# Attention layer on eight cores: four small products of constants between two quarters of tile 0's q product

## The chip, the cores and the metric

The kernel runs on the 8 cores of one Trainium2 chip, the same program on each, every core with its own 512 tokens. The time is that of the slowest core, in microseconds on the device.

## The reference

It computes one block on x (4 x 1024 x 512, f32): a layer norm, attention in which the "sequence" of each token's softmax is its own 16 heads, an output projection with residual, then a layer norm and a product with a binarised weight, with residual.

```python
q = (x @ Wq.T + bq).reshape(B, S, H, D)      # H=16, D=32; k and v likewise
q = _apply_rope(q, cos, sin); k = _apply_rope(k, cos, sin)
qk = einsum('bshd,bstd->bsht', q, k) / sqrt(D)     # 16 x 16 for each token
out = einsum('bsht,bstd->bshd', softmax(qk), v)
out = swapaxes(out, 1, 2).reshape(B, S, E)
x = x + out @ Wo.T + bo
bw = where(w >= 0, 1, -1) * mean(abs(w), axis=1)
x = x + layernorm(x) @ bw.T + bias
```

## The kernel before

Each core has 512 tokens in four tiles of 128. A tile is normalised (stats1, rstd1, normal1), transposed on TensorE (x_T, L734), multiplied with Wk, Wq and Wv (key, query, value), scored and attended in blocks of 32 partitions (L763, L778), projected (out_project), summed with the residual, normalised again, and multiplied with the signs of the last weight (ffn, L793 and L797). Most products run in three parts on rounded halves of both operands: high by high and low by high at L675 (by_high), high by low at L679 (by_low). ScalarE makes the high halves of the weights (split_hi, L225) and of x (xT_high, L253), VectorE the low ones (split_lo, L138, and xT_low, L498).

The q and k products of tile 0 are an exception: they run in full f32 on the weights as loaded, straight from the DMA (as_is, L698), so that TensorE has work before any split is made. Wq and Wk come in four quarters of 256 KB each, and as_is makes one product 128x512 with one quarter, an f32 product that the profile shows as two records. Each waits for its quarter's DMA and for x_raw, tile 0's transposed x that VectorE copies out (L494). k accumulates in bank b0 and q in b1. keep_warm(n) at L690 makes n products of a 128x128 matrix of constants with itself, also f32, into the first 128 columns of bank b3, which nothing reads; each shows as two L692 records. It is called twice: 11 products ahead of x_T(0) and 4 between x_T(0) and the k quarters.

The order of every engine is written out by hand, and nothing is scheduled by a program. SyncE issues the loads in the order x 0, eye, k quarter 0, x 1, k 1, q 0, q 1, k 2, constants, k 3, x 2, q 2, q 3, v 0, x 3, v 1 (L155, L158), with no waits among them. Wv comes in two halves. ScalarE's own queue issues the loads of the signs, Wo and a bias (L209, L214, L220), and the signs' load waits for q_mm, the semaphore that the last quarter of tile 0's q product raises. The split of Wv's second half, wv_hi, stands behind these issues; VectorE's wv_lo and the transposes to k_raw (L524) and q_raw (L518) follow, and behind them GpSimd's adds of biases, qT and kT (L377), and ScalarE's key diagonals (keys_diagonal, L263), which release the next high half of x.

Of the kernel before, what the change touches and what calls it, by code (L numbers as in the profile page):

```python
# [32 lines left out]
def build(nc, x, res, wq, wk, wv, wo, wf, bv, bo, fb, ident, consts, out, v_mem):  # L33
    with ExitStack() as ctx:
# [88 lines left out]
        def chunk(w, c):  # L123
            return w[:, c * E:(c + 1) * E]

        def cols(buf, c):
            return buf[:, c * P:(c + 1) * P]
# [544 lines left out]
        def _(pe):  # L672
# [17 lines left out]
            def keep_warm(n):  # L690
                for _ in range(n):
                    pe.matmul(cols(b3, 0), two_over_e[:], two_over_e[:], start=True, stop=True)  # L692

            def as_is(dst, n, c, done=None):

                pe.wait_ge(w_ld[n][c], 16)
                pe.wait_ge(x_raw_done, 1)
                last = pe.matmul(dst[:], cols(x_raw, c), chunk(stage[n], c), start=(c == 0), stop=(c == KC - 1))  # L698
                if done is not None:
                    last.then_inc(done, 1)  # L700
# [122 lines left out]
            as_is(k_ps[0], "k", 0)  # L823
            as_is(k_ps[0], "k", 1)
            as_is(q_ps[0], "q", 0)
            as_is(q_ps[0], "q", 1)
            as_is(k_ps[0], "k", 2)
            x_T(1)
# [110 lines left out]
```

## Time and profile before

| | us |
|---|---|
| median of 3 runs | 81.86 |
| the runs | 81.89, 81.86, 81.08 |
| the profiled execution | 81.22 |
| its slowest core, first to last instruction | 79.0 (core 5) |
| its fastest core | 77.4 (core 0) |
| TensorE busy on core 5 | 73.0 |

A time holds the span of the slowest core and what lies around it (2.22 us in the profiled execution). The profile's page is of core 5; rows of other cores are named as such. A record is one instruction. PE is TensorE's matrix product, DVE VectorE, ACT ScalarE, POOL GpSimd; SPq and ACTq are the queues from which SyncE and ScalarE issue DMAs. In brackets at a row's end stands how long the engine was idle before it and what ended that. The ends of TensorE's records are modelled, so the distance between starts says more than the duration of one.

### The profile page before, as it was taken

The numbers are of one execution on the slowest core, as the hardware profiler recorded it, in microseconds if no ns is written. First come the engines' busy times: TensorE is split into PE (matmuls) and PEld (weight loads), VectorE is DVE, ScalarE is ACT, GpSimd is POOL, SyncE is SP. The second block draws the span as 40 slices with busy tenths as digits, with TensorE's granted clock in tenths as the row PEclk, the third lists the DMA queues.
The fourth block names the chain that finished last, engine by engine and source line by source line (L and its number), as shares of the span: only waits on it lengthen the run. The fifth ranks groups of instructions, "written<-read, shape, count | busy, mean of one in ns | idle before, by whom it ended". The sixth has DMA issues, their size and how long they took to land.

```text
span 79.0 us, 1490 instructions; the slowest of 8 cores (77.4 to 79.0 us)
## 1 busy us (share of the span) xinstructions
PE 73.0 (92%) x544; PEld 56.3 (71%) x544; DVE 60.6 (77%) x114; ACT 45.5 (58%) x70; POOL 42.9 (54%) x40
## 2 busy tenths in 40 slices
PE   4999949999999999999999999999999999999910
PEld 4997224566878786888786878777787688788900
DVE  3654578799975992899995969997999782798660
ACT  6101259917289389759789976997339592333000
POOL 7940200023496917599994057360796492867830
PEclk9999999999999999999999999999999999999996
DMA  1848999992099979739003190824520000000455
GB/s 10 230 59 313 303 282 323 308 363 108 0 282 336 311 229 340 235 60 209 8 4 127 32 234 11 137 93 172 92 41 0 8 0 0 0 0 0 157 193 182
DMA packets 13158, 11.44 MB, mean 145 GB/s; under 512 B 8928, under 2 KB 9312, under 8 KB 12896
## 3 DMA queue, kind: packets, MB, share of 16 engines
q1 hardware_dynamic: 12000, 7.69, 34.2%
q10 hardware_dynamic: 1152, 3.67, 15.4%
q8 instruction: 4, 0.07, 0.3%
q14 instruction: 2, 0.02, 0.1%
HBM read 9.26 MB, written 2.10 MB: 144 GB/s over the span
## 4 chain that ended last, share of the span: by engine, by line
PE 64%; DMA 10%; POOL 10%; issue 4%; ACT 3%; SPq 3%; DVE 2%; ACTq 0%
PE b L675 25%; PE b L679 12%; DMA stage_q<-in_wq 10%; PE b L698 7%; PE o_ps L778 5%; PE b L797 5%; PE b L793 5%; PE t_ps L734 3%; POOL stage_q L398 3%; PE s_ps L763 2%; ACT k_diag L263 2%; POOL qT L377 2%; POOL kT L377 2%; POOL stage_q L403 2%; SPq L155 1%
## 5 line engine op out<-in xcount | busy, mean ns | idle before, releaser
L263 ACT ACTIVATE k_diag<-kT 32x512 f32<-32x512 f32 x16 | 10.1, 629 | 3.0 <-POOL kT L377 2.9
L263 ACT ACTIVATE p_diag<-probT 32x512 f32<-32x512 f32 x16 | 10.1, 628 | 2.9 <-DVE probT L571 2.8
L377 POOL TENSOR_TENSOR kT<-k_raw,small 128x512 f32<-128x512 f32 x4 | 6.3, 1583 | 7.8 <-DVE k_raw L524 7.8
L363 POOL TENSOR_TENSOR stat<-stat,minus_half 128x1 f32<-128x1 f32 x4 | 3.5, 874 | 11.9 <-DVE stat L470 11.9
L420 POOL TENSOR_TENSOR x_res<-x_in,fb_row 128x512 f32<-128x512 f32 x4 | 5.1, 1285 | 6.8 <-DVE x_in L576 6.8
L675 PE MATMUL b<-wo_hi,oT 128*128 128x512 f32 x32 | 8.4, 404 | 0.0
L675 PE MATMUL b<-wv_hi,xT 128*128 128x512 f32 x32 | 8.1, 395 | 0.0
L377 POOL TENSOR_TENSOR qT<-q_raw,small 128x512 f32<-128x512 f32 x4 | 6.3, 1587 | 2.8 <-DVE q_raw L518 2.8
L692 PE MATMUL b<-two_over_e 128*128 128x128 f32 x30 | 6.1, 387 | 1.1 <-DVE two_over_e L588 1.1
L675 PEld LDWEIGHTS b<-wv_hi,xT 128*128 128x128 f32 x32 | 6.0, 187 | 1.5
L675 PEld LDWEIGHTS b<-wo_hi,oT 128*128 128x128 f32 x32 | 5.8, 188 | 1.6 <-issue 0.4
L675 PE MATMUL b<-wq_hi,xT 128*128 128x512 f32 x24 | 6.8, 420 | 0.0
L675 PE MATMUL b<-wk_hi,xT 128*128 128x512 f32 x24 | 6.8, 418 | 0.0
L692 PEld LDWEIGHTS b<-two_over_e 128*128 128x128 f32 x30 | 5.7, 294 | 1.1 <-DVE two_over_e L588 1.1
L465 DVE BATCH_NORM_STATS2 stat<-x_in 128x6 f32<-128x512 f32 x8 | 5.4, 681 | 1.1 <-DMA x_in<-in_x 1.0
L675 PEld LDWEIGHTS b<-wk_hi,xT 128*128 128x128 f32 x24 | 4.4, 188 | 2.0 <-issue 1.2
L675 PEld LDWEIGHTS b<-wq_hi,xT 128*128 128x128 f32 x24 | 4.4, 188 | 1.7 <-issue 0.9
L288 ACT ACTIVATE yT<-t_ps 128x512 fp32r<-128x512 f32 x4 | 2.4, 596 | 4.9 <-PE t_ps L734 4.9
L734 PEld LDWEIGHTS t_ps<-eye,xn 128*128 128x128 f32 x32 | 3.9, 140 | 1.8 <-issue 0.5
L414 POOL TENSOR_TENSOR x_res<-x_res,bo_row 128x512 f32<-128x512 f32 x4 | 5.1, 1290 | 0.0
L734 PE MATMUL t_ps<-eye,xn 128*128 128x128 f32 x32 | 4.9, 274 | 0.2 <-DVE xn L483 0.2
L698 PE MATMUL b<-stage_q,x_raw 128*128 128x512 f32 x8 | 4.0, 605 | 1.0 <-DMA stage_q<-in_wq 1.0
(81 smaller groups left out, 165.8 us busy)
## 6 DMA issues: line engine op xcount, KB each, us to landing
x_in<-in_x SPq DMA_DIRECT2D x4, 256.0 KB, 6.9
stage_k<-in_wk SPq DMA_DIRECT2D x4, 256.0 KB, 6.9
stage_q<-in_wq SPq DMA_DIRECT2D x4, 256.0 KB, 7.9
stage_v<-in_wv SPq DMA_DIRECT2D x2, 512.0 KB, 9.9
stage_q<-in_wf ACTq DMA_DIRECT2D x1, 1024.0 KB, 6.3
stage_k<-in_wo ACTq DMA_DIRECT2D x1, 1024.0 KB, 10.8
x_res<-in_res ACTq DMA_DIRECT2D x4, 256.0 KB, 5.7
v_mem<-v_b SPq DMA_DIRECT2D x4, 256.0 KB, 2.3
```

What stands on the lines that cost most here:

```text
L263: last = act.activation(dst[t % 2][quad, r * E:(r + 1) * E], src[quad, :], ACT.Copy)
L377: return pool.tensor_tensor(dst[:].rearrange("p (n h) -> p n h", h=H), src[:].rearrange("p (h n) -> p n h", h=H), small[:, at].unsqueeze(1 ...
L414: pool.tensor_tensor(x_res[t][:], x_res[t][:], bo_row[:], ALU.add).then_inc(res_done, 1)
L420: pool.tensor_tensor(x1_fb[t][:], x1[t][:], fb_row[:], ALU.add).then_inc(x1_fb_done, 1)
L465: dve.bn_stats(stat[:, BN], src).then_inc(bn_done, 1)
L675: pe.matmul(dst[:], cols(x_part, c), chunk(w, c), start=(first and c == 0), stop=False)
L679: last = pe.matmul(dst[:], cols(hi, c), chunk(w_lo[n], c), start=False, stop=(c == KC - 1))
L692: pe.matmul(cols(b3, 0), two_over_e[:], two_over_e[:], start=True, stop=True)
L698: last = pe.matmul(dst[:], cols(x_raw, c), chunk(stage[n], c), start=(c == 0), stop=(c == KC - 1))
L734: last = pe.transpose(cols(t_ps, c), cols(src, c), eye[:])
L778: last = pe.matmul(o_ps[32 * r:32 * r + 32, :].rearrange("p (j n) -> p j n", j=QD)[:, :, 32 * m:32 * m + 32], v_t[t % 2][:, pair], p_diag[ ...
L793: pe.matmul(dst[:, part], cols(yT_hi[t % 2], c), chunk(w_sign, c)[:, part], start=(c == 0), stop=False)
```

## The change

One call is added: four more products of constants, between the first and the second quarter of q of tile 0, that is between the third and the fourth of the eight quarter products.

```diff
@@ -823,6 +823,7 @@
             as_is(k_ps[0], "k", 0)
             as_is(k_ps[0], "k", 1)
             as_is(q_ps[0], "q", 0)
+            keep_warm(4)
             as_is(q_ps[0], "q", 1)
             as_is(k_ps[0], "k", 2)
             x_T(1)
```

TensorE's instructions at that place before, with the semaphores that they wait for (w?_ld are the loads of a quarter, b the banks, t_ps the bank of the transposes):

```order
4 L734 MATMUL t_ps<-eye,xn0 128x128 x3
5 L692 MATMUL b3<-two_over_e 128x128 x4
6 L698 MATMUL b0<-stage_k,x_raw 128x512 [waits x_raw_done,wk_ld0]
7 L698 MATMUL b0<-stage_k,x_raw 128x512 [waits x_raw_done,wk_ld1]
8 L698 MATMUL b1<-stage_q,x_raw 128x512 [waits x_raw_done,wq_ld0]
9 L698 MATMUL b1<-stage_q,x_raw 128x512 [waits x_raw_done,wq_ld1]
10 L698 MATMUL b0<-stage_k,x_raw 128x512 [waits x_raw_done,wk_ld2]
11 L734 MATMUL t_ps<-eye,xn1 128x128 [waits x_raw_done,xn_done1]
```

And in the changed kernel, where bank numbers are left out:

```order
5 L692 MATMUL b<-two_over_e 128x128 x4
6 L698 MATMUL b<-stage_k,x_raw 128x512 [waits x_raw_done,wk_ld0]
7 L698 MATMUL b<-stage_k,x_raw 128x512 [waits x_raw_done,wk_ld1]
8 L698 MATMUL b<-stage_q,x_raw 128x512 [waits x_raw_done,wq_ld0]
9 L692 MATMUL b<-two_over_e 128x128 x4
10 L698 MATMUL b<-stage_q,x_raw 128x512 [waits x_raw_done,wq_ld1]
11 L698 MATMUL b<-stage_k,x_raw 128x512 [waits x_raw_done,wk_ld2]
12 L734 MATMUL t_ps<-eye,xn 128x128 [waits x_raw_done,xn_done1]
```

Four instructions without a wait came between the two q quarters, and all that follows on TensorE stands behind them. The other engines' instructions are the same in both kernels.

## Rows read from the trace of the kernel before

**Rows 1.** The page: TensorE's busy time, and its granted clock in 40 slices.
```profile
PE 73.0 (92%) x544; PEld 56.3 (71%) x544; DVE 60.6 (77%) x114; ACT 45.5 (58%) x70; POOL 42.9 (54%) x40
...
PEclk9999999999999999999999999999999999999996
```

**Rows 2.** Span and granted clock of four of the cores.
```profile
core 0: 77.4 us, clock 0.994
core 1: 78.4 us, clock 1.000
...
core 5: 79.0 us, clock 0.992
core 6: 78.9 us, clock 0.990
```

**Rows 3.** Chain that ended last, core 5: start, duration, what.
```profile
3.04 7.79 DMA stage_q<-in_wq
...
10.87 2.84 PE b L698 x6
...
31.79 0.72 DVE k_raw L524
...
32.57 1.54 POOL kT L377
...
42.35 1.08 PE s_ps L763 x32
...
75.48 0.50 DVE b L585
```

**Rows 4.** Timeline of TensorE, core 5: start, duration, engine, line, operation.
```profile
6.27 0.66 PE L734 MATMUL t_ps<-eye,xn 128*128 128x128 f32 x4 [0.15 <-DVE xn L483]
...
7.80 2.05 PE L698 MATMUL b<-stage_k,x_raw 128*128 128x512 f32 x4
10.87 1.98 PE L698 MATMUL b<-stage_q,x_raw 128*128 128x512 f32 x4 [1.03 <-DMA stage_q<-in_wq]
12.70 1.02 PE L698 MATMUL b<-stage_k,x_raw 128*128 128x512 f32 x2
13.55 0.60 PE L734 MATMUL t_ps<-eye,xn 128*128 128x128 f32 x4
13.99 1.02 PE L698 MATMUL b<-stage_k,x_raw 128*128 128x512 f32 x2
14.93 1.17 PE L675 MATMUL b<-wk_hi,xT 128*128 128x512 f32 x4
...
18.65 1.02 PE L698 MATMUL b<-stage_q,x_raw 128*128 128x512 f32 x2
```

**Rows 5.** Chains of core 1 and core 7: the products of constants.
```profile
6.96 0.89 PE b L692 x8
...
1.05 5.06 PE b L692 x22
```

**Rows 6.** Timeline of ScalarE and its queue, core 5.
```profile
19.76 0.38 ACTq L209 DMA_DIRECT2D stage_q<-in_wf  x1
...
21.15 1.06 ACT L225 ACTIVATE wv_hi<-stage_v 128x1024 fp32r<-128x1024 f32 x1 [1.82 <-issue]
...
27.96 2.56 ACT L263 ACTIVATE k_diag<-kT 32x512 f32<-32x512 f32 x4 [1.56 <-POOL kT L377]
```

**Rows 7.** Timelines of core 6: ScalarE, VectorE and TensorE.
```profile
18.81 0.38 ACTq L209 DMA_DIRECT2D stage_q<-in_wf  x1
...
20.20 1.06 ACT L225 ACTIVATE wv_hi<-stage_v 128x1024 fp32r<-128x1024 f32 x1 [0.70 <-DMA stage_v<-in_wv]
...
18.83 1.23 DVE L138 TENSOR_TENSOR wv_lo<-stage_v,wv_hi 128x1024 fp32r<-128x1024 f32 x1 [0.78 <-ACT wv_hi L225]
...
21.64 1.79 DVE L138 TENSOR_TENSOR wv_lo<-stage_v,wv_hi 128x1024 fp32r<-128x1024 f32 x1
...
17.70 1.02 PE L698 MATMUL b<-stage_q,x_raw 128*128 128x512 f32 x2
...
42.28 1.08 PE L763 MATMUL s_ps<-k_diag,qT 128*32 128x128 f32 x32 [0.79 <-POOL qT L377]
```

**Rows 8.** Timeline of TensorE, core 1, at the fourth quarter of k.
```profile
13.04 1.09 PE L698 MATMUL b<-stage_k,x_raw 128*128 128x512 f32 x2
14.24 1.17 PE L675 MATMUL b<-wk_hi,xT 128*128 128x512 f32 x4
```

## The prediction

> **What bounds the kernel now.** I read the page first: TensorE is busy 92% of the span [rows 1], so time added to its queue is likely to reach the end. Then the cores: the measured time is that of the slowest, core 5 with 79.0 us, and core 6 is only 0.1 us behind it, with cores 1 and 0 at 78.4 and 77.4 [rows 2]. The profiled execution took 81.22 us, 2.22 us more than core 5's span.
>
> Then the chain of core 5 [rows 3]. It begins with the DMA of the first quarter of Wq, which lands at 10.83. From there TensorE works without a hole through the quarters of tile 0, its transposes and tile 1's products. The middle of the chain, 28 to 42 us, goes through ScalarE, VectorE and GpSimd (kT, the sums of magnitudes, qT) and comes back to TensorE at 42.35, from where it stays on TensorE until 75.5.
>
> TensorE's timeline of core 5 shows the spot of the change [rows 4]. The two quarters of k run at 7.80, then TensorE idles 1.03 us for the first quarter of Wq, and the two quarters of q run at 10.87 as one stretch of 4 records (two records make one f32 product). The new products go between the second and the third record of that stretch. That is behind the 1.03 us wait, so they can't fill it: the first of them is queued behind the product that waits. The two q quarters take 1.83 us from start to the next start at 12.70, against 1.72 for four records at 0.43 us, so the wait that they could fill, the one for the second quarter of Wq, is 0.11 us.
>
> **What the change adds.** Four products are 8 records. The same four products already run once ahead of the k quarters, and core 1's chain gives them 0.89 us for x8, or 0.111 us each [rows 5]. Before 6 us, the 22 records of the first eleven products took 5.06 us on core 7, 0.23 us each [rows 5]; at that pace eight would take 1.84 us. The two paces are a factor 2 apart, that of TensorE's two levels, 1.2 and 2.4 GHz. The page's clock row stands at its top digit from the start, also where these records are twice as far apart, so for the first slices I go by the records and not by that row. At 10.87 the records of q are 0.43 us apart, as everywhere later (the quarter at 18.65 likewise), and they come straight after the 1.03 us hole [rows 4]: the hole did not take the clock down. So I take the value of the upper level, 0.89 us. Its lower bound is 0.89 less the 0.11 of wait that it can fill, 0.78; its upper bound is 1.84.
>
> Nothing is removed or moved on another engine. The products write a column of bank b3, which nothing holds before tile 1's q product opens it anew; they wait for no semaphore and release none. What is queued behind them on TensorE is the second quarter of q, the third of k, the transposes of tile 1, and all that follows. The DMAs of the weights are issued by SyncE without a wait on TensorE, so they land when they do now.
>
> **How far the 0.89 us goes on core 5.** ScalarE, VectorE and GpSimd move along with it, because each follows TensorE. The transposes of tile 1 (13.55) release xT_high(1), and that VectorE's xT_low(1) with its row of weight splits behind it. The fourth quarter of q (18.65 plus 0.86) counts q_mm up, for which ScalarE's queue waits at L209. Its three DMA issues run from 19.76, and only then does wv_hi start at 21.15, after ScalarE sat idle for 1.82 us [rows 6]. From wv_hi(1) a row without slack goes wv_lo(1), k_raw(1), q_raw(0), qT(0), kT(1), k_diag at 27.96 [rows 6], xT(3), and k_raw at 31.79, kT at 32.57 and the scores of tile 2 at 42.35 [rows 3]. So both roads into 42.35 are late by 0.89, and behind it TensorE has no hole. Core 5 becomes 79.0 + 0.89 = 79.9 us, the time 82.1.
>
> **Cores that have cover.** On core 6 the chain is not TensorE's. There VectorE idles 0.78 us ahead of wv_lo(0) at 18.83, for the DMA of Wv, and TensorE idles 0.79 us at 42.28 for qT [rows 7]. With the change VectorE's queue is late by 0.89 but has 0.78 of cover, so 0.11 is left. ScalarE's issue at 18.81 waits for q_mm, which now comes at 17.70 + 0.86 + 0.89 = 19.45. With its three issues (1.39 us from 18.81 to wv_hi at 20.20) wv_hi starts at about 20.9, ends at 22.0, and wv_lo(1), which starts at 21.64 now, starts at about 22.1: late by 0.4. TensorE's own road has 0.79 of cover at 42.28 and is late by 0.1 there. So core 6 pays about 0.4 us and becomes 79.3. Core 1 lies between. Its fourth quarter of k starts at 13.04 and could be followed at 13.90, and the product behind it starts at 14.24 [rows 8], 0.34 after; core 5 has 0.08 in that place (14.93 less 13.99 and 0.86) [rows 4]. So 0.26 of the 0.89 is taken up, and core 1 becomes 78.4 + 0.63 = 79.0.
>
> **The sum.** By this execution, in which the slowest core was one that TensorE sets, 81.22 + 0.89 = 82.11 us. In an execution whose slowest core is of core 6's sort it is + 0.4. Before's three times are 81.08, 81.86 and 81.89, so the profiled one lies 0.64 below their median, and what made the other two slower the trace does not show: late weights ahead of the insertion (full price) or behind it, or late Wv (part of the price). I take 0.65, about the middle of 0.4 and 0.89, on the median: 81.86 + 0.65 = 82.5 us, 0.8% more.
>
> **The clock, and what the skill says.** The records show the clock rise once, between the first eleven products and the four behind the transposes [rows 5], and no later fall before the last slice [rows 1]. As they show it, products here have nothing to save. The Trainium skill (TensorE: Matmul & The Clock Gate, "What's actually happening") says that the lower rate is TensorE's default and that activity releases it, which is a reason for small products beside waits for DMA. By that rule, executions in which the weights come later than here could lose the upper level around 10 us and be saved by the change. The trace bears out the rise after the first products, and against the rest it has the hole of 1.03 us without a fall.
>
> **Rivals.**
> 1. The full price on the median. The slowest core is as a rule one whose q or k quarters came late, and each pays 0.89 to 1.0: 81.86 + 0.89 = 82.75, up to 82.9. For it: core 5 in this very execution. Against it: core 6 is only 0.1 us behind and has cover, and the maximum over eight cores goes to whichever is then last.
> 2. The clock, the other side. In slower executions a core loses the upper level at such a hole. The stretch of the six quarters behind it on core 5 (10.87 to 13.72 in the chain, 2.85 us [rows 3]) would then take twice that, 2.85 more, against 0.89 for the products. It decides as soon as more than 0.89 us of upper-level work would have run at the lower level. That core gains up to 2.0, and then one of core 6's sort sets the end: 79.3 + 2.22 = 81.5 us, or 78.9 + 2.22 = 81.1 where Wv comes late enough to cover its whole price, which is 0.9% under the median. For it: before's median is 0.64 above the profiled execution. Against it: the rows show no such fall, and a whole such stretch (2.85) would be far more than the 0.64.
> 3. The products are hidden. Late second quarters of Wq, third or fourth of Wk (as on core 1 [rows 8]), or late Wv, take them up on the slowest core: 81.86 + 0.0 to 0.3, about 82.0. For it: the covers of core 6. Against it: none of the waits behind the insertion in these rows is as long as 0.89.
> 4. The products meet the lower level. They cost 1.84 and, with the records around them at the same pace, the time is 81.86 + 1.84 = 83.7. For it: no row behind the rise of the clock.
>
> **Chances.** Forecast, part of the price paid (0.3 to 0.85): 0.42. Rival 1: 0.28. Rival 2: 0.08. Rival 3: 0.18. Rival 4: 0.04. The range runs from 81.7, which takes in most of rival 3, to 83.2, which takes in rival 1 with the spread of the runs (0.8 us between the three). A change of 1% (0.82 us) is about what a measurement of this kernel can tell from none. Forecast and rival 3 lie inside 1%, except for the upper edge of the forecast, while rival 1 and rival 4 lie above; part of rival 1, at 0.89, falls inside by the spread, and as much of the forecast falls outside. With a little more of the latter: faster 0.06, within 1% 0.54, slower 0.40.
>
> **What the new profile should show.** On TensorE's timeline eight L692 records between the two q quarters, 0.89 us from the first to the next quarter. On cores without a wait for weights, the transposes of tile 1 later by 0.8 to 0.9 relative to those of tile 0 (6.27 and 13.55 on core 5 [rows 4], of which 1.03 is the hole). TensorE's wait for qT at 42 us shorter on cores of core 6's sort. Records of q and k at 0.43 us as before. The forecast is wrong if the records ahead of or behind the products are 0.86 us apart in either kernel, if the products stand in what is a wait for the second quarter of Wq, or if the slowest cores hold their Wv wait on VectorE and their end doesn't move.

## The result, and the profile after

The changed kernel took 82.60 us (median of 22 runs, 81.84 to 86.59), the kernel before, run beside it, 82.03 us (median of 22). The ratio is 1.0086, with a 95% interval from 1.0059 to 1.0114. On 82.03 that is 0.70 us more, with 0.48 to 0.94 as its bounds. So it is slower, clear of the noise, and inside 1%. The ratios here and below leave out executions in which one die ran longer at a lower clock, and those that took over 1.5% more than the fastest of the same kernel; that is why 1.0086 is not the quotient of the two medians, 1.007.

The profiled execution took 82.47 us. The slowest core is core 7 now, and core 6 is among the fastest (span and mean granted clock):

```profile
core 6: 78.7 us, clock 0.994
core 7: 80.2 us, clock 0.990
```

TensorE's timeline on core 7, start, duration, line and operation, to be read against [rows 4]:

```profile
6.59 0.83 PE L734 MATMUL t_ps<-eye,xn 128*128 128x128 f32 x4 [0.47 <-DVE xn L483]
...
8.29 1.96 PE L698 MATMUL b<-stage_k,x_raw 128*128 128x512 f32 x4
11.23 1.13 PE L698 MATMUL b<-stage_q,x_raw 128*128 128x512 f32 x2 [0.98 <-DMA stage_q<-in_wq]
12.19 1.05 PE L692 MATMUL b<-two_over_e 128*128 128x128 f32 x8
13.08 1.02 PE L698 MATMUL b<-stage_q,x_raw 128*128 128x512 f32 x2
13.94 1.02 PE L698 MATMUL b<-stage_k,x_raw 128*128 128x512 f32 x2
14.80 0.60 PE L734 MATMUL t_ps<-eye,xn 128*128 128x128 f32 x4
```

The hole ahead of the first q quarter is still there, 0.98 us long, and the eight records follow it. From their start to the next quarter's it is 0.89 us. The slowest core of before had the first q quarter at 10.87 and the transposes of tile 1 at 13.55 [rows 4]. Here they are at 11.23 and 14.80, so of 1.25 us, 0.36 came with the DMA and 0.89 with the products.

The chain that ended last, core 7, against [rows 3]:

```profile
3.05 8.14 DMA stage_q<-in_wq
11.23 1.13 PE b L698 x2
12.36 0.89 PE b L692 x8
13.25 1.72 PE b L698 x4
...
33.05 0.72 DVE k_raw L524
33.83 1.55 POOL kT L377
...
43.58 1.08 PE s_ps L763 x32
...
76.72 0.50 DVE b L585
```

It is the chain of before with one more link. The 1.25 us of the transposes is 1.26 at k_raw, 1.23 at the scores of tile 2 and 1.24 at the last product's exit. Nothing on the way took any of it up, on the core that decides.

ScalarE and its queue on core 7, against [rows 6]:

```profile
21.01 0.38 ACTq L209 DMA_DIRECT2D stage_q<-in_wf  x1
...
22.40 1.06 ACT L225 ACTIVATE wv_hi<-stage_v 128x1024 fp32r<-128x1024 f32 x1 [1.84 <-issue]
...
29.23 2.56 ACT L263 ACTIVATE k_diag<-kT 32x512 f32<-32x512 f32 x4 [1.58 <-POOL kT L377]
```

The load of the signs went from 19.76 to 21.01, wv_hi from 21.15 to 22.40 and k_diag from 27.96 to 29.23. All three moved with TensorE, as the road through q_mm says.

The scores of tile 2 on the core of the changed kernel that waits longest for qT, core 0, against the 0.79 us of core 6 in [rows 7]:

```profile
42.00 1.08 PE L763 MATMUL s_ps<-k_diag,qT 128*32 128x128 f32 x32 [0.43 <-POOL qT L377]
```

In this execution no core has more than 0.43 us of that cover left. In before's, three cores had more: 0.79 on core 6, 0.69 on core 3 and 0.54 on core 4, and these are the three on which VectorE waited ahead of the first half's wv_lo for a high half that came late with Wv. Core 3 of before:

```profile
18.06 1.23 DVE L138 TENSOR_TENSOR wv_lo<-stage_v,wv_hi 128x1024 fp32r<-128x1024 f32 x1 [0.47 <-ACT wv_hi L225]
...
41.47 1.08 PE L763 MATMUL s_ps<-k_diag,qT 128*32 128x128 f32 x32 [0.69 <-POOL qT L377]
```

The other five cores of before wait 0.15 to 0.37 us for qT. The executions differ in when the loads land, so that the products went into this wait is read from all eight cores and not from one core in both kernels.

The spans of all cores in all executions show both the price and the cover. In the runs beside the first experiments, before's 232 core spans had their minimum at 77.3 and their median at 78.8 us, and the changed kernel's 96 had 78.2 and 79.3. The fastest core pays 0.9 us; in before's profile that is core 0, which has no hole ahead of its quarters and waits 0.17 us for qT. The middle one pays 0.5. In the 176 core spans of the 22 runs above, the changed kernel's median is 79.1, which would make it 0.3; before's spans of that set are not on record.

### The profile page after: what moved, and what is told of

Same layout as the page of the kernel before. It is cut to its first block, busy times and chain, and to the rows that moved or that the text cites. A ratio compares the mean times of both kernels' runs of the same rounds, so it can differ in the third digit from the quotient of the medians.

```text
span 80.2 us, 1506 instructions; the slowest of 8 cores (78.7 to 80.2 us)
## 1 busy us (share of the span) xinstructions
PE 74.0 (92%) x552; PEld 57.4 (72%) x552; DVE 60.6 (76%) x114; ACT 45.5 (57%) x70; POOL 42.9 (53%) x40
## 4 chain that ended last, share of the span: by engine, by line
PE 64%; DMA 10%; POOL 8%; issue 6%; ACT 3%; SPq 3%; DVE 2%; ACTq 0%
PE b L675 24%; PE b L679 12%; DMA stage_q<-in_wq 10%; PE b L698 7%; PE o_ps L778 5%; PE b L797 5%; PE b L793 5%; PE t_ps L734 3%; PE s_ps L763 2%; ACT k_diag L263 2%; POOL kT L377 2%; POOL qT L377 2%; POOL stage_q L403 2%; PE b L692 1%; SPq L155 1%
## 5 line engine op out<-in xcount | busy, mean ns | idle before, releaser
L692 PE MATMUL b<-two_over_e 128*128 128x128 f32 x38 | 7.2, 364 | 1.1 <-DVE two_over_e L588 1.1
L692 PEld LDWEIGHTS b<-two_over_e 128*128 128x128 f32 x38 | 6.8, 272 | 1.5 <-DVE two_over_e L588 1.1
```

## The experiments

All ratios are against the kernel before, run beside each. "Core spans" are of every core in every execution of that kernel.

### The change again, and twice as many products

The first was the changed kernel once more.

> The changed kernel itself, beside the next three. Theory A (each product costs TensorE 0.22 us, the slowest core passes on most of it): ratio 1.005 to 1.011, fastest core's span 0.9 us above that of before, slowest 0.4 to 0.9 above. Theory B (products cost 0.89 and give back by a clock that is lost less often): the same ratio, but mean granted clock over the cores higher than before's by 0.002 or more.

The ratio was 1.0038, interval 0.9977 to 1.0098, so this comparison was too noisy to tell the change from none, and it does not contradict 1.0086. The core spans do tell: minimum 78.2 against 77.3, median 79.3 against 78.8. Of theory B's sign, a mean granted clock higher by 0.002, the record says two things: over all executions it is 0.9967 against 0.9930, so the sign is met, but over the executions that the ratios use it is 0.9981 against 0.9967, so it is not. A small gain by the clock is not excluded by this run.

The second has eight products instead of four:

```diff
             as_is(q_ps[0], "q", 0)
+            keep_warm(8)
             as_is(q_ps[0], "q", 1)
```

> Eight products in the same place, where the change has four. Theory A: the cover (late Wv on some cores, at most 0.8 us) is used up by the first four, so the next four pay in full: +0.7 + 0.89 = 1.6 us over before, ratio 1.018 to 1.022. Theory B (the four buy clock, which is worth about 0.2 us): the second four buy nothing more and cost 0.89, also 1.6 us; but the granted clock stays at the level of four. Theory C (the +0.7 is a fixed cost of switching operands or banks between the two q quarters, not the products' own time): +0.7 to 0.9, ratio about 1.009 to 1.011.

The ratio was 1.0213, interval 1.0126 to 1.0299, about 1.75 us. The fastest core span is 79.2, 1.0 above that with four; the median is 79.9, 0.6 above four and 1.1 above before. So the price grows with the number of products, and the fixed cost (theory C) is out; between theories A and B, which expect the same ratio, this run does not decide. On the median core the second four cost less than the 0.89 of theory A, in six executions. In the profile no core waits more than 0.18 us for qT, where before's had up to 0.79 and the change's up to 0.43: eight products have used that cover up.

### Sixteen products

```diff
             as_is(q_ps[0], "q", 0)
+            keep_warm(16)
             as_is(q_ps[0], "q", 1)
```

> Sixteen products between the two q quarters. Theory A: the cover is used up, so it is longer than the kernel with eight by 8 x 0.22 = 1.78 us on the median core, and by 3.57 over before on the fastest core; ratio to before 1.040 to 1.045. Theory C' (each further product is hidden in part, as the step of the median core from four to eight, 0.6, could say): median core +1.2 over eight.

The ratio was 1.0424, interval 1.0358 to 1.0490. TensorE's timeline of core 0:

```profile
11.02 1.12 PE L698 MATMUL b<-stage_q,x_raw 128*128 128x512 f32 x2 [1.13 <-DMA stage_q<-in_wq]
11.99 3.73 PE L692 MATMUL b<-two_over_e 128*128 128x128 f32 x32
15.56 1.02 PE L698 MATMUL b<-stage_q,x_raw 128*128 128x512 f32 x2
```

32 records take 3.57 us, 0.112 each. The median core span is 81.9 us against 78.9 of before beside it, 3.0 us more, and the step from eight (1.1 over its own before) is 1.9, which is the full 1.78 within the noise. By 4, 8 and 16 products the median core pays 0.5, 1.1 and 3.0 us, while TensorE is given 0.89, 1.78 and 3.57. About 0.4 to 0.7 us is taken up once and no more, which is what a cover of fixed size does, and the medians themselves are good to 0.2 us (the change's was 79.1 and 79.3 in two sets). The fastest core span is 80.7, 3.2 over before's 77.5, somewhat under the 3.57 expected. C' is out.

### The same four where nothing waits

```diff
             pe.wait_ge(v_done, 4)
+            keep_warm(4)
             out_project(3)
```

> The kernel before with the four products at 64 us, ahead of out_project(3), where TensorE has no hole on any core until the end, instead of at 11 us. Theory A (the change's price was 0.89 of TensorE time, less than that on cores which also wait for Wv between 17 and 22 us): here no core has cover, so every core is longer by 0.89, the median core span too (in the changed kernel that rose by 0.3 to 0.5, the fastest by 0.9). Ratio 1.009 to 1.013. Rival (four products cost about 0.5 us wherever they stand, some of it hidden in TensorE's own queue): median core span +0.5, ratio 1.006.

TensorE's timeline of core 0 at the new place:

```profile
63.57 0.60 PE L734 MATMUL t_ps<-eye,xn 128*128 128x128 f32 x4
64.01 1.06 PE L692 MATMUL b<-two_over_e 128*128 128x128 f32 x8
64.82 2.10 PE L675 MATMUL b<-wo_hi,oT 128*128 128x512 f32 x8
```

The ratio was 1.0134, interval 1.0067 to 1.0201. The median core span is 79.75 against 78.9, so it rose by 0.85 us; the minimum by 0.9. In the early place the median rose by 0.5, the minimum by the same 0.9. The ratio alone would not decide, as its interval holds 1.0086 too. By the spans the products cost the same at both places, and the difference is what the cores wait for behind the early one.

### Ahead of the wait instead of behind it

```diff
+            keep_warm(4)
             as_is(q_ps[0], "q", 0)
             as_is(q_ps[0], "q", 1)
```

> The four products stand ahead of the first q quarter, so ahead of the wait for it, instead of behind it. Theory A: cores that wait there (core 5 of before by 1.03 us, cores 2 and 7 of the changed kernel by 0.77 and 0.98) hide most or all of the 0.89; the other cores pay as before. Since the slowest cores are often the waiting ones: +0.2 to +0.6 us, ratio 1.003 to 1.007, and on a core that waits the hole shrinks by 0.89. Rival (the slowest core is set by the number of products wherever they stand): ratio 1.0086 as in the changed kernel.

The ratio was 1.0012, interval 0.9957 to 1.0066. Core 1 of this kernel, and below it core 0, which has no hole:

```profile
9.18 1.12 PE L698 MATMUL b<-stage_k,x_raw 128*128 128x512 f32 x2 [0.27 <-DMA stage_k<-in_wk]
10.14 1.05 PE L692 MATMUL b<-two_over_e 128*128 128x128 f32 x8
11.98 1.98 PE L698 MATMUL b<-stage_q,x_raw 128*128 128x512 f32 x4 [0.79 <-DMA stage_q<-in_wq]
...
7.38 1.95 PE L698 MATMUL b<-stage_k,x_raw 128*128 128x512 f32 x4
9.17 1.05 PE L692 MATMUL b<-two_over_e 128*128 128x128 f32 x8
10.06 1.88 PE L698 MATMUL b<-stage_q,x_raw 128*128 128x512 f32 x4
```

On core 1 the products run while the DMA of Wq is under way, and 0.79 us of wait is left, so they cost nothing there. On core 0 they push the quarters back by 0.89. The slowest cores of this execution, 1 and 6 with 80.1 and 79.9 us, are both of the first sort. The median core span is 79.2, as with the change (79.3), since the middle core has no hole. The ratio is below the 1.003 to 1.007 expected, with an interval that reaches over it, and it is lower than the change's 1.0086; its interval reaches only just over that one's lower edge of 1.0059. But the two come from different sets of runs, and beside this one the change itself gave 1.0038 with an interval that holds 1.0012. So the rows show that the place ahead of the wait is free on a waiting core; how much of 0.6 us that is worth to the slowest core is not settled.

### Is the clock at stake?

Theory B says that such products buy clock. Two kernels take the four products ahead of the k quarters away, one putting them in the place of the change:

```diff
-            keep_warm(4)
             as_is(k_ps[0], "k", 0)
             as_is(k_ps[0], "k", 1)
             as_is(q_ps[0], "q", 0)
+            keep_warm(4)
             as_is(q_ps[0], "q", 1)
```

> The four products that stood ahead of the k quarters are taken out there and stand between the two q quarters, so their number is that of before. Theory A: ahead of the k quarters they lie in the wait for x_raw (first k quarter starts 0.15 us after their end), so taking them out there gives back at most 0.15 us, and in the new place they cost 0.7: ratio 1.006 to 1.010. Theory B (what counts for the clock is that some products run around there): the clock may be lost at 7 us, when TensorE idles for x_raw, and then the records of the quarters are 0.86 us apart instead of 0.43 and the ratio is above 1.02. Theory D (the price is of the sum of TensorE's instructions): ratio 1.000.

The ratio was 1.0067, interval 1.0005 to 1.0129. It is near the change's price though TensorE has no more instructions than before, which speaks against theory D, if narrowly. It is far from the 1.02 of theory B, though executions with one very late core are among those that the ratio leaves out. Taken out ahead of the k quarters, the products leave a wait for x_raw of the same length. On core 2, and below it on core 6:

```profile
6.03 1.11 PE L734 MATMUL t_ps<-eye,xn 128*128 128x128 f32 x4
8.02 1.95 PE L698 MATMUL b<-stage_k,x_raw 128*128 128x512 f32 x4 [0.88 <-DVE x_raw L494]
...
6.77 1.11 PE L734 MATMUL t_ps<-eye,xn 128*128 128x128 f32 x4 [0.65 <-DVE xn L483]
8.76 3.75 PE L698 MATMUL b<-stage_k,x_raw 128*128 128x512 f32 x4 [0.88 <-DVE x_raw L494]
12.30 1.91 PE L698 MATMUL b<-stage_q,x_raw 128*128 128x512 f32 x2
14.01 1.11 PE L692 MATMUL b<-two_over_e 128*128 128x128 f32 x8
```

Core 6 has the k and q records 0.86 us apart until 14 us, and spans 82.1 us. Its clock was not lost at 7 us, as theory B had it, but had not risen yet: its transposes at 6.77 take 1.11 us for four, like those of core 2, where 0.66 is the time at the upper level [rows 4], and core 2's quarters then run at the upper level while core 6's do not. Whether the four products would have brought the rise forward on core 6 this execution can't show. The other kernel has nothing in the new place:

```diff
-            keep_warm(4)
             as_is(k_ps[0], "k", 0)
```

> The four products ahead of the k quarters are left out and nothing is added. Theory A with the clock (they lie in the wait for x_raw and only keep TensorE's clock up): the fastest cores' spans as before's within 0.2 us, but more cores whose quarters run at 0.86 us for a pair of records doubled, so spans 2 us and more over the median on 5 to 15% of cores, and a mean granted clock lower by about 0.01, as in the kernel in which they were moved. Rival (it was the products between the q quarters, late, that made those cores slow): as many slow cores as before.

The ratio was 1.0028, interval 0.9982 to 1.0075, and the fastest core span is 77.8 against 77.5. TensorE on core 6, and below it on core 1:

```profile
6.58 0.66 PE L734 MATMUL t_ps<-eye,xn 128*128 128x128 f32 x4 [0.84 <-DVE xn L483]
8.11 3.42 PE L698 MATMUL b<-stage_k,x_raw 128*128 128x512 f32 x4 [0.88 <-DVE x_raw L494]
...
6.77 0.66 PE L734 MATMUL t_ps<-eye,xn 128*128 128x128 f32 x4 [1.52 <-DVE xn L483]
8.30 2.25 PE L698 MATMUL b<-stage_k,x_raw 128*128 128x512 f32 x4 [0.87 <-DVE x_raw L494]
```

The windows of core 6 in its profile (columns: stretch, length, busy time with count for each engine, granted clock, DMA share, GB/s):

```profile
7.00:8.00 1.00, 0.23 (x3) 0.00 (x0) 0.69 (x1) 0.00 (x1) 0.00 (x0) 1.00 0.85 207
8.00:9.00 1.00, 0.89 (x2) 0.30 (x2) 0.09 (x1) 0.63 (x1) 0.00 (x0) 0.80 1.05 346
9.00:10.00 1.00, 1.00 (x2) 0.50 (x2) 0.93 (x4) 0.00 (x0) 0.00 (x0) 0.50 1.00 348
```

The granted clock falls to 0.50, the level of 1.2 GHz, after TensorE has idled 0.84 us for xn, run four transposes and idled 0.88 us for x_raw. So it can fall here. The two waits alone don't decide it: core 1 idled 1.52 and 0.87 us at the same places, and its quarters run at the upper level.

A core whose mean granted clock is between 0.90 and 0.985 is counted here as one that had a fall; a core whose clock rose late can escape the count, as core 6 above does with a mean of 1.000. In the first two sets of runs that holds for 17 of before's 424 core spans, of the kernel without those four for 19 of 96, with them moved for 16 of 96. The share grew four- to fivefold, as expected. But the falls are of two sizes. All 17 of before's cores span 81.8 to 84.0 us. Of the 19 without the four products, 17 span 79.4 to 80.0, which is 0.3 to 0.9 above the median of 79.1, and two span 82.1 and 83.0. So what the four products at 7 us keep away is the small fall, and a core with a small fall ends no later than the slowest core of an execution of before can without any (80.1); that is why the time hardly shows it (1.0028). The expected sign, cores of 2 us over the median, does not tell the kernels apart: 9 of 96, against 14 of 192 of before beside it. The fastest core span is 0.3 us above before's, where 0.2 was allowed.

For the change itself it is 14 of 272, or 5%, against before's 4%. Of the large falls it has 5 of 272, against before's 17 of 424. These counts show no saving by the added four; they are too small to exclude one of a few per cent of the cores.

### Can the hole be closed instead?

The hole is a DMA that comes late, so these kernels move loads. First, x 1 is loaded behind q's first quarter:

```diff
-            load_x(1)
             weight("k", wk, 1)
             weight("q", wq, 0)
+            load_x(1)
```

> The loads on SyncE's queue in the order k 0, k 1, q 0, x 1, q 1 instead of k 0, x 1, k 1, q 0, q 1: it goes at the hole ahead of the first q quarter, which the added products did not fill. Theory A (the slowest core is often one whose first q quarter came 0.8 to 1.2 us late): those holes shrink by about 0.7 us, the time of a 256 KB load in that stretch, and the slowest core gains 0.2 to 0.6 us, ratio 0.993 to 0.998. Rival (x 1 becomes the late one, VectorE's statistics and tile 1's transposes wait): ratio 1.000 to 1.008, with TensorE waiting for xn.

The ratio was 1.0059, interval 1.0010 to 1.0107: the rival. Core 1's TensorE has no hole at 9.34, but VectorE waits for x 1 and TensorE for qT:

```profile
9.34 2.27 PE L698 MATMUL b<-stage_q,x_raw 128*128 128x512 f32 x4
...
9.50 0.69 DVE L465 BATCH_NORM_STATS2 stat<-x_in 128x6 f32<-128x512 f32 x1 [2.09 <-DMA x_in<-in_x]
...
42.37 1.08 PE L763 MATMUL s_ps<-k_diag,qT 128*32 128x128 f32 x32 [0.75 <-POOL qT L377]
```

The wait was expected on TensorE for xn. It came on VectorE instead, and on TensorE only at 42 us, where all eight cores now wait 0.74 to 0.77 us for qT; before, three of them waited over 0.5. Four executions stand behind this ratio.

Then ScalarE's queue issues the load, at the start of its program:

```diff
+            act.dma_start(stage["q"][:, QUARTERS[0]], wq[0]).then_inc(w_ld["q"][0], 16)
             act.wait_ge(half_done, 1)
...
-            weight("q", wq, 0)
```

> ScalarE's queue, idle until 5 us, issues the load of q's first quarter at its start, so SyncE's five issues before it no longer stand ahead of it, and those behind it come 0.45 us earlier. If the hole ahead of the first q quarter is the queue order (issued at 3.04 behind five others), it goes and the slowest core gains 0.2 to 0.6 us, ratio 0.993 to 0.998. Rival (the bandwidth is the limit, a load that comes earlier makes another later): x 0 or the first k quarter lands later, x_T(0) starts later, ratio 1.000 to 1.010.

The ratio was 1.0227, interval 1.0158 to 1.0296. Core 6 of it, VectorE above and TensorE below:

```profile
5.23 0.69 DVE L465 BATCH_NORM_STATS2 stat<-x_in 128x6 f32<-128x512 f32 x1 [2.09 <-DMA x_in<-in_x]
...
7.74 1.11 PE L734 MATMUL t_ps<-eye,xn 128*128 128x128 f32 x4 [1.62 <-DVE xn L483]
8.64 1.91 PE L692 MATMUL b<-two_over_e 128*128 128x128 f32 x8
10.35 3.62 PE L698 MATMUL b<-stage_k,x_raw 128*128 128x512 f32 x4
```

The hole ahead of the first q quarter is gone on all eight cores, as expected. But x 0 lands 2.09 us after VectorE is ready for it, so TensorE idles 1.62 us ahead of the transposes; the clock is at its lower level for the k quarters too, eight records of constants taking 1.71 us and a k record 0.85. With x 1 issued there as well, it was no better:

```diff
+            act.dma_start(x_in[1][:], x[1]).then_inc(x_in_ld[1], 16)
+            act.dma_start(stage["q"][:, QUARTERS[0]], wq[0]).then_inc(w_ld["q"][0], 16)
```

> As the one before, with x 1 issued by ScalarE too, ahead of the q quarter. If issue order and time are the limit: holes at the first q quarter under 0.3 us, ratio 0.992 to 0.998. Rival as before: x 0 and the first k quarters share the DMA engines with two more loads from the start and come later, ratio 1.002 to 1.012.

The ratio was 1.0264, interval 1.0185 to 1.0342. The rival held in both as to what comes late, but both ratios lie above its ranges, which ended at 1.010 and 1.012; neither range reckoned with the lower clock seen on core 6. Last, the change's four products on top of that kernel:

> The kernel with both loads issued by ScalarE, and the four products of the change between the first two q quarters. Theory A (the price of the four is 0.89 of TensorE's time less what the core waits for anyway behind them): median core span 0.3 to 0.9 above the kernel without them; nearer to 0.9 if Wv comes early there, nearer to 0.3 if it comes late.

The ratio was 1.0356, interval 1.0269 to 1.0443, and the median core span 80.65 against 80.0, so 0.65 us for the four, inside what was expected. The spread of the spans here is large, 77.8 to over 82, so that number is rough. None of the kernels tried beats the one before.

## Why the prediction was right, and where it was not

**Price.** 0.89 us was forecast for the eight records, and they took 0.89 in the changed kernel's chain and 0.112 each in the kernel with sixteen products. The lower bound of 0.78, with 0.11 of wait taken up, was not used: core 7 shows the two quarters around the products without a wait.

**The road to the end.** The forecast that a late q_mm makes ScalarE's issues, wv_hi, kT and the scores late by the whole amount held on core 7, place by place against before's core 5. The four products at 64 us, behind that road, cost the median core 0.85 us: with nothing left to wait for, the price goes to the end in full.

**The cover.** The forecast took 0.65 us as a middle between cores that pay 0.89 and cores that pay 0.4, and 0.70 was measured. The runs with 8 and 16 products show a cover of fixed size, and the wait for qT, 0.79 us on one core before, is at most 0.43 with four products and 0.18 with eight. That late Wv makes this cover is borne out by before's cores: those where VectorE waits ahead of the first wv_lo are the three with the longest wait for qT. What single cores pay was not put to the test, as for core 1 with 0.63, and it stays argued. The working for core 6 left out a term: ScalarE's queue issues 0.25 us after q's last quarter has ended (17.70 + 0.86 to 18.81 [rows 7], and 18.65 + 0.86 to 19.76 on core 5 [rows 6]), so wv_hi would have started at 21.1 and core 6 would have paid about 0.55, not 0.4.

That the forecast came so near is in part luck: the equal weight of the two sorts of core was a choice. The median core paid less than 0.65, 0.3 to 0.5 us, and the time of the slowest core came nearer to the full price. The profiles say why. In the nine of kernels with before's order of loads, the slowest core is in six one with a hole ahead of the first q quarter, of 0.66 to 1.15 us; and a core on which that hole is 0.4 us or longer waits at most 0.21 us for qT. The core that is last by the DMA is thus one without cover.

**The clock.** Here a step missed. The prediction said that the hole of 1.03 us did not take the clock down and that products here have nothing to save, because the rows showed no fall. A fall does occur in 17 of before's 424 core spans, and without the four products at 7 us on a fifth of the cores. What holds is narrower: with products between the two q quarters that share was not seen to be lower (14 of 272). That they stand behind the hole, and an earlier four ahead of the quarters, would explain it; this is argued. The rule that activity releases the clock (the Trainium skill, TensorE: Matmul & The Clock Gate, "What's actually happening") agrees with the kernel without those four, where a fall is seen on 19 of 96 core spans; the one trace of before could not show that.

**The rivals.** The full price on the median (82.75, 0.28) is not what was measured, though it was so on the profiled core; on 82.03 it would be 82.92, a ratio of 1.0108 within the interval's upper end of 1.0114. It can't be excluded, only that it is less likely. The hidden products (0.0 to 0.3 us) and the gain by the clock lie outside the interval of 0.48 to 0.94, and the lower clock level was not met on any core of the profile. The median of before moved from 81.86 to 82.03 with more runs; the forecast of 82.5 stood on the first.

**Open.** Whether the change makes long executions rarer or more frequent: its three longest took 84.6 to 86.6 us, while none of before's 22 beside it passed 84. In each of the three one core alone is that late, at 82.4, 84.4 and 83.2 us with a mean granted clock of 0.979, 0.952 and 0.979. In the next set 2 of its 12 were above 85, and 7 of before's 29. No experiment here tells whether that is more than chance.

## What to carry to other kernels

An instruction put behind a wait can't fill that wait: on a core that waits for the DMA the same four products pushed what follows back by their whole 0.89 us when they stood behind the wait, and ran inside it when they stood one line up. Before adding work to keep the clock up, find the place where TensorE idles and see which engine it waits for. And price an insertion on several cores: the fastest core gives the full price, the middle one shows the cover, and the metric takes the core that is last, which here was often the one without cover.

## What the runs showed of the hardware that was not expected

- On core 6 of the kernel without the four products the clock fell from 2.4 to 1.2 GHz after two waits of TensorE of 0.84 and 0.88 us with four transposes between them (granted clock 0.50 from 9 us). The length of the waits does not foretell it: on core 1 of the same execution they were 1.52 and 0.87 us and the clock held, and single waits of 0.66 to 1.18 us for the first q quarter, behind the k quarters, never brought a fall in the profiles.
- The column of the granted clock reads 1.00 over stretches in which records run at half pace: core 6 of the kernel with the products moved, with k records 0.86 us apart, has a mean of 1.000. The distance between records is the surer sign there.
- Issuing one 256 KB load earlier and from another queue made the first load, issued at 0.74 us, land 0.63 to 2.09 us after VectorE was ready on the eight cores, against 0.18 to 0.84 before. That the loads share the DMA engines from the start would explain it; this is argued.
